# Decoder kernel of one core: in the attention with heads of 16, values of two quads side by side at the head of every second step, four places for transposed probabilities

## Chip, cores and metric

The kernel runs on one core of a Trainium2 chip. The metric is the device time of one execution in microseconds, the median of three runs.

## What is computed

Two decoder layers on x of shape (16, 128, 256) in float32, with a context (16, 128, 128): six blocks, each `x = layernorm(x + block(x))`. They are causal attention (16 heads of 64), a gated mixture of eight experts, a gated feed-forward net with 16 routed experts, attention with a band mask of 8 (16 heads of 16), attention over the context (16 heads of 16), and a mixture with eight experts and a top-1 gate. The change touches the fourth and the fifth, which run as one stage:

```python
attn = softmax(where(mask, q @ k.T * HD ** -0.5, -1e9))   # block 4; block 5 has no mask, keys and values from the context
out = attn @ v                                            # 16 heads of 16
x = layernorm(x + out.reshape(b, n, c) @ Wproj + bproj)
```

## The kernel before

All engines run programs written out by hand, ordered against each other by semaphores. The stage with heads of 16 works on 8 groups G of four sequences: groups 0 to 3 are block 4 (with the mask), groups 4 to 7 block 5. A sequence has 16 heads, taken in 4 quads of 4 heads, so there are 128 quads n, 16 a group. Lists of work give the order of every engine; `n_order` (L1646) gives TensorE's, step by step. In step n TensorE does, in this order:

- `s`, L1883: scores of quad n (behind a product that puts in the mask, L1894, in block 4; L1897 are two products of 256 columns) into one of two banks. It waits until the exponentials of quad n-2 are done, which free the bank.
- `zt`, L1938: two transposes of z of the sequence finished before, in steps n = 4k+1 (lag 9).
- `t`, L1902: four transposes of the probabilities of quad n-2 (L1907).
- `pv`, L1910: values of quad n-3, eight products of 17 columns (four heads, each in two passes) at partitions 0, 32, 64 and 96 of bank 3 (L1921). It waits for the copy of that quad's transposed probabilities to SBUF (`pt_ready`, L1613).
- `zb`, L1926: four transposes back of a sequence's z, in steps 4k+3 (lag 7); `o`, L1946: the output product (L1952), in steps 4k+2 (lag 10).
- a piece of the projections of the next group (`n_fill_of`, L1633): transposes of x in steps 0 and 2 of a group (L1869), key products in steps 4 and 5, query products in 6 and 8, value products in 9, 10, 12 and 14 (L85 to L87, each product as three).

ScalarE (`n_order_scalar`) does in step n: the copy of the transposed probabilities of quad n-2 if that is odd (L2014), the exponentials of quad n (L2037), a copy of z in steps 4k+1 (L2054), a copy of zT in steps 4k (L2058), which waits for `zt` of TensorE's step 4k+1, and the upper half of a projection (L1996). VectorE (`n_order_vector`) does the maximum of quad n (L2140), in steps 4k the division that makes z (L2098, L2100), the copy of the transposed probabilities of quad n-2 if that is even (L2145), pieces of the layer norm (in steps 4k the normalised X, L2118, for which GpSimd makes the reciprocal root) and the lower halves of the projections (L2064, L2077, L2092). SyncE lays out keys and queries by DMA after the scores that read the old ones. The transposed probabilities have two places, `N.PT[:, n % 2]`, filled from two PSUM banks.

Of the kernel before, what the change touches and what calls it, by code (L numbers as in the profile page):

```python
# [16 lines left out]
F32, F32R, BF16, I32 = DT.float32, DT.float32r, DT.bfloat16, DT.int32  # L17
# [4 lines left out]
P = 128  # L22
B, S, D = 16, 128, 256
# [5 lines left out]
QH = 4  # L29
# [60 lines left out]
def program(nc, x_in, ctxT_in, itokT_in, w_a1, w_e1i, w_e1o, w_ffn, w_a4, w_a5, w_e6i, w_e6o,  # L90
# [8 lines left out]
    KB = 1024  # L99
    keep = Region(nc, base, 34 * KB)  # L100
    r3 = Region(nc, keep.end, 16 * KB)
    r1 = Region(nc, r3.end, 64 * KB)
# [29 lines left out]
    ps = nc.alloc_psum_tensor("ps", [P, 8, GT], F32)  # L132


    def pair(region, name, shape):
        return region.place(name + "_h", shape, F32R), region.place(name + "_l", shape, F32R)
# [85 lines left out]
    m = r2.again()  # L222
# [940 lines left out]
    m = r2.again()  # L1163
# [423 lines left out]
    N = Stage()  # L1587
    m = r2.again()
# [10 lines left out]
    N.zT = m.place("nzT", [P, 2, DC, S], F32)  # L1599
    N.rec = m.place("nrec", [P, H], F32)  # L1600
    N.zr = m.place("nzr", [P, 4, S], F32)
    N.PT = m.place("nPT", [P, 2, QH, S], F32)
    N.XT0 = pair(Region(nc, m.at, 8 * KB), "nXT0", [P, DC, GT])
    N.Kc0 = pair(Region(nc, keep.start + B * D * 4, 8 * KB), "nKc0", [P, DC, GT])
    f_last = Region(nc, r1.start + 8 * FU * 4, 4 * KB).place("f3last", [P, GB, D], F32)
# [7 lines left out]
    def pt_ready(n):  # L1613

        return N.s["pt_odd" if n % 2 else "pt_even"], n // 2 + 1

    SB = (0, 1)
    TB, ZB5, EB = (2, 7), 3, 6
# [5 lines left out]
    def n_filled(G, f):  # L1624

        return G * NF + f + 1

    def n_fills(G):
        at = {0: ("x", 0), 2: ("x", 1), 4: ("k", 0), 5: ("k", 1), 6: ("q", 0), 8: ("q", 1),
              9: ("v", 0), 10: ("v", 1), 12: ("v", 2), 14: ("v", 3)}  # L1630
        return {k: (kind, (G, j)) for k, (kind, j) in at.items()}

    def n_fill_of(n):  # L1633

        G, k = divmod(n, NQ)
        return [n_fills(G + 1)[k]] if G + 1 < NGG and k in n_fills(G + 1) else []

    def n_quad(kind, n, lag=0):
        return [(kind, n - lag)] if 0 <= n - lag < NQUADS else []

    def n_seq(kind, n, lag):
        return [(kind, (n - lag) // 4)] if (n - lag) % 4 == 0 and 0 <= (n - lag) // 4 < NSEQS else []
# [3 lines left out]
    def n_order():  # L1646

        order = list(n_fills(0).values())
        for n in range(N_STEPS):
            order += n_quad("s", n) + n_seq("zt", n, 9) + n_quad("t", n, 2) + n_quad("pv", n, 3)  # L1650
            order += n_seq("zb", n, 7) + n_seq("o", n, 10) + n_fill_of(n) + n_following(n)
        return order

# [32 lines left out]
    def n_following(n, later=0):  # L1686

        k = n - (NQUADS - NQ)
        order = [("m" + kind, at.index(k)) for kind, at in (("b", M_B_AT), ("x", M_X_AT), ("l", M_L_AT), ("d", M_D_AT), ("g", M_G_AT)) if k in at]
        blocks = [("mu", M_U_AT.index(k - later))] if k - later in M_U_AT else []  # L1690
        return blocks + order if k == NQ else order + blocks
# [164 lines left out]
    def n_tensor(pe, after, projections):  # L1856
        s = N.s
# [52 lines left out]
        def values(n):  # L1910
            G, k = divmod(n, NQ)
            b, q = divmod(k, 4)
            if q == 0:
                pe.wait_ge(s["g_evac"], n_filled(G, NV + b))
                if n == 0:
                    pe.wait_ge(s["z_zeroed"], 1)
                else:
                    pe.wait_ge(s["zr_ready"], n // 4)
            pe.wait_ge(*pt_ready(n))
            for i in range(QH):  # L1920
                last = nc.tensor.matmul(ps[ZROWS * i:ZROWS * i + ZW, ZB5, q * S:(q + 1) * S], N.V[:, G % 2, b, 4 * q + i, :],  # L1921
                                        N.PT[:, n % 2, i, :], start=True, stop=True)
            if q == 3:
                last.then_inc(s["z_full"], 1)

# [68 lines left out]
    def n_hi(act, kind, i, out, signal, **bias):  # L1994
        act.wait_ge(N.s["g_full"], n_filled(i[0], {"x": 0, "k": NK, "q": NQF}[kind] + i[1]))
        nc.scalar.activation(out, n_bank((kind, i)), ACT.Identity, **bias).then_inc(signal, 1)  # L1996
# [12 lines left out]
    def n_scalar(act, after):  # L2009
        s = N.s  # L2010

        def transposed_p(n):
            act.wait_ge(s["pt_full"], n + 1)
            nc.scalar.activation(N.PT[:, n % 2, :, :].rearrange("p a b -> p (a b)"), ps[:, TB[n % 2], :],  # L2014
                                 ACT.Identity).then_inc(s["pt_odd"], 1)

        act.wait_ge(s["g_evac"], n_filled(0, NQF + 1))
        act.sem_inc(waited_act, 1)
        act.wait_ge(zeroed, 2)
        n_lay_queries(act, 0, 1)  # L2020
        for kind, i in n_order_scalar():
            if kind == "me":
                act.wait_ge(M6.s["step"], 8)
                nc.scalar.activation(M6.ex[:, 0:8, :], M6.lg[:, 0:8, :], ACT.Exp, scale=2.0).then_inc(M6.s["ex_ready"], 1)
            elif kind == "x":
                if i[0] > 0:
                    n_hi(act, kind, i, N.XT[0][:, i[1], :], s["xt_hi"])
            elif kind in ("k", "q"):
                if i[0] > 0:
                    n_hi_qk(act, i[0], kind, i[1])  # L2030
            elif kind == "t":
                if i % 2:
                    transposed_p(i)
            elif kind == "s":
                act.wait_ge(s["s_max"], i + 1)
                for j in range(QH):
                    last = nc.scalar.activation(N.Pr[:, i % 4, j, :], ps[:, SB[i % 2], j * S:(j + 1) * S], ACT.Exp,  # L2037
                                                bias=negm[:, i % 4, j:j + 1])
                last.then_inc(s["p_ready"], 1)
            elif kind == "mx":  # L2040
                if i == DC:
                    for j in range(2):
                        act.wait_ge(N.k_laid[j], NGG * LAID)
                        act.sem_inc(waited_act, 1)
                        act.wait_ge(N.q_laid[j], NGG * LAID)
                        act.sem_inc(waited_act, 1)
                after["x"](i)
            elif kind == "mu":
                after["u"](0, i)
            elif kind == "ze":  # L2050
                act.wait_ge(s["z_full"], i + 1)
                if i > 0:
                    act.wait_ge(s["zb_full"], i)
                nc.scalar.activation(N.zr[:, :, :].rearrange("p a b -> p (a b)"), ps[:, ZB5, :],  # L2054
                                     ACT.Identity).then_inc(s["zr_ready"], 1)
            elif kind == "zt":
                act.wait_ge(s["zt_full"], i + 1)
                nc.scalar.activation(N.zT[:, i % 2, :, :].rearrange("p a b -> p (a b)"), ps[:, EB, 0:D],  # L2058
                                     ACT.Identity).then_inc(s["zt_ready"], 1)
# [21 lines left out]
    def n_vector(v, link, of_ffn, c6, after):  # L2081
        s = N.s
# [40 lines left out]
        for kind, i in n_order_vector():  # L2123
            if kind == "x":
                if i[0] > 0:
                    n_lo_x(v, *i)
            elif kind in ("k", "q"):
                if i[0] > 0:
                    n_lo_qk(v, i[0], kind, i[1])
            elif kind == "v":  # L2130
                value(*i)
                if i[0] == 0:
                    of_ffn[0](i[1])
            elif kind == "fs":
                of_ffn[1]()
            elif kind == "fn":
                of_ffn[2]()
            elif kind == "s":
                v.wait_ge(s["s_full"], i + 1)
                nc.vector.reduce_max(negm[:, i % 4, :], ps[:, SB[i % 2], :].rearrange("p (h k) -> p h k", h=QH), AX.X,  # L2140
                                     negate=True).then_inc(s["s_max"], 1)
            elif kind == "t":
                if i % 2 == 0:
                    v.wait_ge(s["pt_full"], i + 1)
                    nc.vector.tensor_copy(N.PT[:, i % 2, :, :].rearrange("p a b -> p (a b)"), ps[:, TB[i % 2], :]).then_inc(s["pt_even"], 1)  # L2145
            elif kind == "zn":
                normalised(i)
            elif kind == "na":
                norm_a(i)
            elif kind == "ns":  # L2150
                norm_stats(i)
            elif kind == "nb":
                norm_b(i)
            elif kind == "mx":
                mix_transposed_x(v, c6, i)
            elif kind == "ml":
                copy_logits(v, c6, i)
            elif kind == "mg":
                gate_scale(v, c6, 0, i)
            elif kind == "mu":  # L2160
                after["u"](0, i)
            elif kind == "mv":
                v.wait_ge(prep_done, U_PAIR6)
                mix_biases(c6, 0)
# [299 lines left out]
```

## Time and profile before

| | us |
|---|---|
| median of three runs (1538.55 to 1539.8) | 1539.14 |
| profiled execution, its own time | 1538.04 |
| its span, first to last instruction | 1536.2 |
| TensorE busy | 1501.1 (98%) |
| VectorE busy | 989.6 (64%) |
| ScalarE busy | 729.0 (47%) |
| GpSimd busy | 205.7 (13%) |

PE is TensorE's matmul, PEld its weight loads, DVE is VectorE, ACT is ScalarE, POOL is GpSimd. Matmuls overlap in the records, each starting before the one ahead has ended, so their durations (0.27 us and more) add up to more than the time they take; the chain of waits has what each block adds. The stage with heads of 16 runs from 882 to 1164 us.

### The profile page before, as it was taken

Reading aid. Unit: us, or ns where it says so; the run is one execution under the profiler, and the core shown is the slowest. Engines: PE = TensorE matmul, PEld = TensorE weight load, DVE = VectorE, ACT = ScalarE, POOL = GpSimd, SP = SyncE. Lnnn points to the kernel's source line nnn. Section 1 sums busy time; section 2 is a strip of 40 time slices with the busy share of each in tenths; the row PEclk is TensorE's granted clock in tenths of the full one; section 3 lists DMA queues with packets and bytes.
Section 4 is the critical chain, followed back from the end, with each engine's and each line's share of the span. In section 5 each row is a group of like instructions: output and inputs, shape, how many; then the busy total and the mean of one; then the engine's idle time right before and its main releaser. Section 6 shows DMA issues by size and latency. Waiting matters only on the chain.

```text
span 1536.2 us, 28590 instructions
## 1 busy us (share of the span) xinstructions
PE 1501.1 (98%) x11018; PEld 1308.8 (85%) x11018; DVE 989.6 (64%) x2129; ACT 729.0 (47%) x1878; POOL 205.7 (13%) x217
## 2 busy tenths in 40 slices
PE   7999999899999999999899999999999999999997
PEld 7999999799999999988788877777777989999997
DVE  6777777855544455577665577788887464544546
ACT  4666666622222222223233277788885444444443
POOL 2223323310000000000200034122221200000001
PEclk9999999999999999999999999999999999999999
DMA  6000100010010101100000377688760000000001
GB/s 221 1 15 1 43 2 1 29 54 28 26 42 15 52 27 39 34 1 35 1 14 1 58 104 119 83 101 123 116 94 28 15 15 28 28 27 27 28 0 55
DMA packets 43480, 66.50 MB, mean 43 GB/s; under 512 B 4592, under 2 KB 34032, under 8 KB 43248
## 3 DMA queue, kind: packets, MB, share of 16 engines
q1 hardware_dynamic: 42944, 64.70, 20.4%
q8 instruction: 68, 1.11, 0.3%
q10 hardware_dynamic: 432, 0.39, 0.2%
q14 instruction: 36, 0.29, 0.1%
HBM read 36.24 MB, written 2.10 MB: 25 GB/s over the span
## 4 chain that ended last, share of the span: by engine, by line
PE 89%; DVE 7%; ACT 1%; issue 1%; DMA 1%; POOL 0%; DVEq 0%; SPq 0%; ACTq 0%; POOLq 0%
PE ps L85 23%; PE ps L86 23%; PE ps L87 22%; PE ps L1907 3%; PE ps L1921 3%; PE ps L397 2%; PE ps L1952 2%; PE ps L1897 2%; PE ps L422 2%; PE ps L409 2%; PE ps L1935 1%; PE ps L1894 1%; DVE X L1518 1%; PE ps L1943 0%; DMA nQs<-nQc_h 0%
## 5 line engine op out<-in xcount | busy, mean ns | idle before, releaser
L874 ACT ACTIVATE m2hT_h<-ps 128x512 fp32r<-128x512 f32 x128 | 76.7, 599 | 281.3 <-PE ps L87 281.2
L1009 DVE TENSOR_TENSOR m6hT_l<-m6h,m6hT_h 128x512 fp32r<-128x512 f32 x128 | 88.6, 692 | 164.8 <-ACT m6hT_h L872 164.8
L1011 DVE SCALAR_TENSOR_TENSOR m2hT_l<-ps,m2hT_h 128x512 fp32r<-128x512 f32 x128 | 88.4, 691 | 163.4 <-ACT m2hT_h L874 163.4
L871 ACT ACTIVATE m6h<-ps,m6b 128x512 f32<-128x512 f32 x128 | 88.2, 689 | 196.9 <-PE ps L87 193.0
L2037 ACT ACTIVATE nPr<-ps,negm 128x128 f32<-128x128 f32 x512 | 147.2, 384 | 22.6 <-DVE negm L2140 22.0
L87 PE MATMUL ps<-w_h,m6hT_l 128*128 128x256 f32 x512 | 144.4, 282 | 0.0
L85 PE MATMUL ps<-w_h,m6hT_h 128*128 128x256 f32 x512 | 143.5, 280 | 0.6 <-DVE m6hT_l L1009 0.6
L86 PE MATMUL ps<-w_l,m6hT_h 128*128 128x256 f32 x512 | 143.7, 281 | 0.0
L87 PE MATMUL ps<-m2w_h,m2hT_l 128*128 128x256 f32 x448 | 126.8, 283 | 0.0
L86 PE MATMUL ps<-m2w_l,m2hT_h 128*128 128x256 f32 x448 | 126.7, 283 | 0.0
L85 PE MATMUL ps<-m2w_h,m2hT_h 128*128 128x256 f32 x448 | 126.3, 282 | 0.0
L2140 DVE TENSOR_REDUCE negm<-ps 128x4 f32<-128x512 f32 x128 | 88.1, 688 | 38.8 <-PE ps L1897 38.1
L913 POOL TENSOR_TENSOR rstd<-veps,mhalf 128x4 f32<-128x4 f32 (+1 forms) x9 | 10.1, 1121 | 694.4 <-DVE veps L1068 691.3
L85 PE MATMUL ps<-m6XT_h,w_h 128*128 128x512 f32 x256 | 101.5, 396 | 0.6 <-DVE m6hT_l L1009 0.6
L85 PEld LDWEIGHTS ps<-w_h,m6hT_h 128*128 128x128 f32 x512 | 96.4, 188 | 6.5 <-DVE m6hT_l L1009 0.9
L86 PE MATMUL ps<-m6XT_l,w_h 128*128 128x512 f32 x256 | 101.3, 396 | 0.0
L86 PEld LDWEIGHTS ps<-w_l,m6hT_h 128*128 128x128 f32 x512 | 96.4, 188 | 5.5
L87 PE MATMUL ps<-m6XT_h,w_l 128*128 128x512 f32 x256 | 100.5, 393 | 0.0
L475 ACT ACTIVATE wPr<-ps,negm 128x128 f32<-128x128 f32 x256 | 91.0, 383 | 11.6 <-DVE negm L566 11.6
L87 PEld LDWEIGHTS ps<-w_h,m6hT_l 128*128 128x128 f32 x512 | 96.2, 188 | 0.0
L320 POOL TENSOR_TENSOR wPr<-wPr,wrec 128x512 f32<-128x512 f32 x64 | 67.0, 1068 | 170.7 <-DVE wrec L571 170.7
L85 PEld LDWEIGHTS ps<-m2w_h,m2hT_h 128*128 128x128 f32 x448 | 85.5, 191 | 4.8
(325 smaller groups left out, 4326.7 us busy)
## 6 DMA issues: line engine op xcount, KB each, us to landing
nKm<-nKc_h SPq DMA_DIRECT2D x64, 128.0 KB, 4.3
nQs<-nQc_h SPq DMA_DIRECT2D x62, 128.0 KB, 5.7
raw<-in_w_e1i SPq DMA_DIRECT2D x9, 512.0 KB, 3.2
raw<-in_w_e1o SPq DMA_DIRECT2D x9, 512.0 KB, 3.2
raw<-in_w_e6i SPq DMA_DIRECT2D x9, 512.0 KB, 3.3
raw<-in_w_e6o SPq DMA_DIRECT2D x9, 512.0 KB, 3.2
nKm<-nKc_l SPq DMA_DIRECT2D x32, 128.0 KB, 4.9
nQs<-nQc_l SPq DMA_DIRECT2D x31, 128.0 KB, 5.5
```

The lines of the kernel that those rows point to most:

```text
L85: nc.tensor.matmul(out, wh, xh, start=start, stop=False, **kw)
L86: nc.tensor.matmul(out, wh, xl, start=False, stop=False, **kw)
L87: return nc.tensor.matmul(out, wl, xh, start=False, stop=stop, **kw)
L320: nc.gpsimd.tensor_tensor(own, own, scale.unsqueeze(2).broadcast_to([P, QH, S]), ALU.mult).then_inc(s["p_ready"], 1)
L475: last = nc.scalar.activation(W.Pr[:, p % 3, half, j, :], ps[:, WSB[half], j * S:(j + 1) * S], ACT.Exp, bias=negm[:, n % 4, j:j + 1], accu ...
L871: nc.scalar.activation(c.h32[:, u % 2, :], ps[:, u % 2, :], ACT.Gelu, bias=bias)
L874: nc.scalar.activation(c.hT[0][:, ch, :], ps[:, u % 2, :], ACT.Relu).then_inc(c.s["hi_ready"], 1)
L1009: last = nc.vector.tensor_tensor(c.hT[1][:, ch, :], c.h32[:, u % 2, :], c.hT[0][:, ch, :].bitcast(F32), ALU.subtract)
L1011: last = nc.vector.scalar_tensor_tensor(c.hT[1][:, ch, :], ps[:, u % 2, :], 0.0, c.hT[0][:, ch, :].bitcast(F32), ALU.max, ALU.subtract)
L1907: last = nc.tensor.transpose(ps[:, TB[n % 2], i * S:(i + 1) * S], N.Pr[:, n % 4, i, :], ident[:, :])
L2037: last = nc.scalar.activation(N.Pr[:, i % 4, j, :], ps[:, SB[i % 2], j * S:(j + 1) * S], ACT.Exp, bias=negm[:, i % 4, j:j + 1])
L2140: nc.vector.reduce_max(negm[:, i % 4, :], ps[:, SB[i % 2], :].rearrange("p (h k) -> p h k", h=QH), AX.X, negate=True).then_inc(s["s_max"], 1)
```

## The change

TensorE's order is changed. In even steps the values of quads n-4 and n-3 stand next to each other ahead of the scores; in odd steps there are none. An even quad's values come one step later than before, an odd quad's come in the same step, ahead of its scores and transposes. The transposed probabilities get four places of 128x512 each, at another address (44 KB into a region whose contents there are not used at that time); what lies behind the old place keeps its address. The orders of the other engines stay.

```diff
-    N.PT = m.place("nPT", [P, 2, QH, S], F32)
+    N.PT = Region(nc, r1.start + 44 * KB, 8 * KB).place("nPT", [P, 4, QH, S], F32)
+    m.at += 4 * KB
...
         for n in range(N_STEPS):
-            order += n_quad("s", n) + n_seq("zt", n, 9) + n_quad("t", n, 2) + n_quad("pv", n, 3)
+            if n % 2 == 0:
+                order += n_quad("pv", n, 4) + n_quad("pv", n, 3)
+            order += n_quad("s", n) + n_seq("zt", n, 9) + n_quad("t", n, 2)
             order += n_seq("zb", n, 7) + n_seq("o", n, 10) + n_fill_of(n) + n_following(n)
...
                 last = nc.tensor.matmul(ps[ZROWS * i:ZROWS * i + ZW, ZB5, q * S:(q + 1) * S], N.V[:, G % 2, b, 4 * q + i, :],
-                                        N.PT[:, n % 2, i, :], start=True, stop=True)
+                                        N.PT[:, n % 4, i, :], start=True, stop=True)
...
-            nc.scalar.activation(N.PT[:, n % 2, :, :].rearrange("p a b -> p (a b)"), ps[:, TB[n % 2], :],
+            nc.scalar.activation(N.PT[:, n % 4, :, :].rearrange("p a b -> p (a b)"), ps[:, TB[n % 2], :],
                                  ACT.Identity).then_inc(s["pt_odd"], 1)
...
-                    nc.vector.tensor_copy(N.PT[:, i % 2, :, :].rearrange("p a b -> p (a b)"), ps[:, TB[i % 2], :]).then_inc(s["pt_even"], 1)
+                    nc.vector.tensor_copy(N.PT[:, i % 4, :, :].rearrange("p a b -> p (a b)"), ps[:, TB[i % 2], :]).then_inc(s["pt_even"], 1)
```

## Rows read from the trace of the kernel before

**Rows 1.** Busy us by stretch: length, PE, PEld, DVE, ACT, POOL; clock, DMA, GB/s.
```profile
1061.50:1064.57 3.07, 3.07 (x37) 2.31 (x35) 3.00 (x7) 2.81 (x9) 1.75 (x2) 1.00 1.03 154
1064.57:1068.69 4.12, 4.12 (x42) 3.21 (x41) 3.69 (x8) 4.12 (x15) 0.79 (x2) 1.00 1.17 124
1068.69:1072.76 4.07, 4.07 (x38) 3.03 (x37) 3.59 (x8) 3.66 (x13) 0.00 (x0) 1.00 1.17 132
1077.82:1082.24 4.42, 4.42 (x42) 3.40 (x40) 3.48 (x8) 3.19 (x10) 1.92 (x1) 1.00 1.07 145
1086.28:1089.34 3.06, 3.06 (x36) 2.27 (x34) 2.99 (x7) 2.74 (x9) 0.00 (x0) 1.00 1.00 148
918.17:921.55 3.38, 3.38 (x39) 2.56 (x37) 3.20 (x7) 2.73 (x10) 0.00 (x0) 1.00 1.06 140
926.11:932.01 5.90, 5.90 (x46) 4.19 (x45) 3.58 (x7) 3.82 (x13) 0.00 (x0) 1.00 1.10 179
947.56:951.27 3.71, 3.71 (x40) 2.86 (x39) 3.64 (x6) 2.41 (x8) 3.35 (x2) 1.00 0.46 51
```

**Rows 2.** Waits from 888 to 1160 us: who for whom, us, times, longest.
```profile
PEld ps L1921 <- issue: 20.3, 121, 0.2
...
PEld ps L1921 <- ACT nPT L2014: 0.7, 4, 0.2
```

**Rows 3.** Chain of waits in block 5, from step 80: start us, us, what.
```profile
1061.27 0.23 PE ps L1897 x2
1061.50 0.44 PE ps L1907 x4
1061.94 0.34 PE ps L1921 x8
1062.29 0.58 PE ps L1869 x4
...
1063.11 0.24 PE ps L1943 x2
...
1064.13 0.44 PE ps L1897 x2
...
1065.35 1.06 PE ps L1952 x4
...
1067.87 0.59 PE ps L1935 x4
...
1069.47 0.43 PE ps L85
...
1070.14 0.23 PE ps L87
```

**Rows 4.** Chain of waits in block 4, steps 29 to 33.
```profile
949.24 0.23 PE ps L1894
...
950.71 0.32 PE ps L1894
...
958.05 2.33 DVE X L2118
```

**Rows 5.** ScalarE's timeline, steps 80 and 81: start us, us, instruction.
```profile
1062.27 1.14 ACT L2037 ACTIVATE nPr<-ps,negm 128x128 f32<-128x128 f32 x4 [0.26 <-DVE negm L2140]
1063.38 0.39 ACT L2058 ACTIVATE nzT<-ps 128x256 f32<-128x256 f32 x1
1063.67 0.59 ACT L1996 ACTIVATE f3XT_h<-ps 128x512 fp32r<-128x512 f32 x1
1064.14 0.60 ACT L2014 ACTIVATE nPT<-ps 128x512 f32<-128x512 f32 x1
```

**Rows 6.** VectorE's timeline, steps 80 and 81.
```profile
1061.54 0.69 DVE L2140 TENSOR_REDUCE negm<-ps 128x4 f32<-128x512 f32 x1 [0.25 <-PE ps L1897]
...
1062.43 0.42 DVE L2100 TENSOR_TENSOR nz<-ps,nrec 128x256 f32<-128x256 f32 x1
```

**Rows 7.** Chain of waits at step 113, where the z transposes wait for VectorE.
```profile
1126.19 0.44 DVE nz L2100
1126.62 0.04 issue
1126.67 0.44 PE ps L1943 x2
```

## Prediction

> **What bounds the kernel now.** I read the busy table by stretches first, cut into half rounds of two steps in the part with heads of 16 (882 to 1164 us). TensorE is busy for the whole of every stretch, VectorE and ScalarE for nine tenths or more of some (3.00 and 2.81 of 3.07 us) [rows 1]. So TensorE sets the pace, and two others are close behind. Then the table of waits: TensorE hardly waits for anybody in this stretch; what stands ahead of its weight loads for the values, L1921, is "issue", 20.3 us in 121 stops, 0.17 us each, against 0.7 us for the probabilities that ScalarE copies [rows 2]. Then the chain of waits, in which TensorE's blocks stand end to end, so the length of a piece is what that block adds to the time [rows 3]. The reader is to see that a block behind a block of values is longer than the same block elsewhere: four transposes 0.58 or 0.59 instead of 0.44, a projection product 0.43 instead of 0.23, scores 0.44 instead of 0.24 [rows 3]; the mask product 0.32 instead of 0.23 [rows 4]. The values are the only products with 17 columns at four places of the array, so entering them and leaving them costs something that belongs to neither neighbour: 0.17 in, and 0.09 to 0.21 out. Last the ScalarE and VectorE timelines around one step, to see when the operands that the moved block needs are ready [rows 5, 6].
>
> **The change, part by part.** Before, step n holds scores s(n), transposes of probabilities t(n-2), values pv(n-3), then the z transposes, the output product and a projection. After, pv(n-4) and pv(n-3) stand ahead of s(n) in even steps. No instruction is added or removed: 128 blocks of values become 64 pairs.
>
> Gross gain. A lone block takes 0.34 [rows 3]. The second of a pair has no entry; it is two passes of 128 columns, and a transpose of 128 columns takes a quarter of 0.44, 0.11, so 0.22; no row shows a pair, so I take 0.23, between 0.21 and 0.34 (nothing shared at all). One exit of two falls away as well. For the four steps from s(80) to s(84), counted from the end of one s block to the end of another: the first half (a step divisible by 4 and the next) had 0.44+0.34+0.58+0.24+0.24+0.44+0.34+0.44 = 3.06 (t, pv, x, s, zT, t, pv, s; the trace has 3.07), and has 0.44+0.44+0.24+0.24+0.44+0.57+0.44 = 2.81 after, with the pair at 0.34+0.23. The second half, 4.12 before, loses one block's 0.34 and the exits 0.20 (output product) and 0.15 (z back) against 0.57-0.34+0.21 that the pair brings: 3.87 [rows 1, 3]. With a mask, where s behind a pair costs 0.32+0.23 [rows 4], a half gains 0.25 to 0.40. Over 64 pairs some 17 us if nobody waits (10 us with 0.34 for the second quad).
>
> The Trainium skill, "TensorEngine Tiling (Array Packing)", Key Properties, says that changing the tiling mode drains TensorE, and the trace agrees with it by the 0.17 and the exits [rows 2, 3]. By that rule alone the change saves a drain per pair and the kernel is faster by the gross gain; it is the first rival below.
>
> New waits. In a pair, pv(n-3) is an odd quad, and its probabilities are copied by ScalarE (L2014) after t(n-3) of the step before. Until now s(n) and t(n-2) ran between that transpose and pv(n-3); now nothing but the pair's first block and the tail of step n-1 does. Queued behind that waiting block on TensorE stands s(n), and behind s(n) the maximum and the exponentials of quad n. In a first half the copy is late, and I follow it from the end of s(80), which is 1061.50, as zero:
> - VectorE takes the maximum at 0.04, the reciprocal and the product that gives z, which ends at 1.35 [rows 6]. Step 81 has the transposes of that z ahead of t(79). Now that pv(77) is gone from step 80, TensorE is at them at 0.44 (t) + 0.44 (x) + 0.24 (s) = 1.12, so it waits until 1.38; and after such a wait they take 0.44 from 0.04 behind the product's end [rows 7], to 1.83, and t(79) ends at 2.27.
> - ScalarE has the exponentials from 0.77 on [rows 5], then the copy of zT at 1.87, the eviction of x 0.29 later, and the copy of quad 79 another 0.47 later (the spacings of the three rows), at about 2.63, ending at 3.23.
> - pv(79) begins 0.03 later and, with nothing of it overlapped, takes about 0.41 (0.34 and what a block's start overlaps with its forerunner), to 3.67; then s(82) 0.44, to 4.11. Before it was at 3.07 [rows 1]. So this half becomes 1.04 longer, not 0.25 shorter.
> - Without an eviction in between the copy starts as t(n-3) ends, at 2.31, and s ends at 3.79; before 3.06 [rows 1]: 0.73 longer.
> - With long projections: the half with two key products, 4.07 before, comes to 4.14 (+0.07); with a query and a value product, 4.42 before, copy at 3.19 to 3.79, comes to 4.67 (+0.25) [rows 1].
> - Second halves: t(n-3) is followed by the four z transposes, the copy is ready some 0.07 after the pair wants it: each is 0.2 shorter (0.27 with a mask).
>
> Sum for one group of 16 steps of the second attention: 1.04+0.07+0.25+0.73 - 4 x 0.2 = +1.3 us. Three such groups, +3.9. First attention: the mask makes every s 0.23 longer, so more of the copy is hidden: x half +0.85 (3.38 to 4.23), key half -0.40 (from 5.90), query half -0.2, value half +0.20 (from 3.71), second halves 4 x -0.27: -0.6 a group, three groups -1.8 [rows 1]. The fourth, which projects for the second attention, +0.3. The last group has no projections but pieces of the mixture: 0.73 and 1.04 and twice some 0.25, less 0.8: +1.5. Together +3.9 us: some 17 saved, some 21 of new waits. A stall of 2.3 us at 958 to 960, where VectorE waits for X with TensorE behind it [rows 4], is set by GpSimd's work and would eat what the first two groups save: I put +0.6 for it, half of what they save.
>
> The other edits: four places for transposed probabilities in place of two, at another address. The copies write as many bytes; at two places pv(n-4) and pv(n-3) would have blocked t(n-2); with four nothing waits for them. So they cost nothing and need no cover. The earlier values of quads 3 modulo 4 (by s and t, 0.9 us) let ScalarE copy z sooner; nobody on the chain waits for it in a group, so 0, at best a few tenths a group. No DMA queue is crossed: keys and queries are laid out after s_full, which moves with s by at most 1 us, and they have a whole half group of time.
>
> The profiled execution's span is 1536.2 us, its own time 1538.04, the median of the runs shown 1539.14. So 1538.04 + 4.5 = 1542.5, and 1.1 for the median: 1543.6.
>
> **Rivals.**
> 1. The pair brings its gain, since the copies are in time: for it speaks that TensorE is the bound and waits for nobody today [rows 1, 2]. Against it, that the copy of quad 79 ended in the trace only at 1064.74 [rows 5], when s(82) was already done (1064.57) [rows 3]: the new order asks for it before that. All gain, no waits: 1539.1-17 = 1522; with half of the waits, 1533.
> 2. Gain and waits cancel within 3 us: the z product or the copies come some 0.1 us sooner a half than I put them (32 halves, 3 us). 1540.
> 3. Slower by much more, a ring instead of a stall: copy of quad n-3, second block of the pair, s(n), maximum, exponentials, copy of quad n-1. Its length is 0.41+0.44+0.04+0.69+0.04+1.14+0.6, 3.4 us for two steps [rows 3, 5, 6], and with ScalarE's other work on it (zT, an eviction, z: 0.3 to 1.2) 3.7 to 4.6, where two steps last on average (3.07+4.12)/2 = 3.6 [rows 1]. From the point at which ScalarE's extra work on the ring is over 0.6 us it is the bound in all pairs, then also second halves gain nothing: 1544 + 32 x 0.2 = 1550.
> 4. The change doesn't do what it says: the second block pays an entry too. The gross gain then falls from 17 to 10 and the second halves lose their gain: 1549.
>
> **How the numbers follow.** The forecast, a net loss of 3 to 8 us, 0.52; rival 1 0.20; rival 2 0.18; rivals 3 and 4 together 0.10. A measurement tells a difference of 0.2%, 3.1 us, from none. Faster by over 0.2%: rival 1, 0.20. Within it: rival 2 and a lower part of the forecast, 0.24. Slower: 0.56. The range goes from 1531 (waits not quite half of what I count) to 1551 (rivals 3 and 4). For the likeliest case alone it is 1540 to 1548.
>
> **What would show it.** In the profile after: stops of "issue" ahead of L1921 fall from 121 to about 64; no z transpose or projection is lengthened by an exit any more, only L1894 and L1897. L1921 waits for ScalarE's copy (L2014) some 15 us in 30 to 50 stops instead of 0.7, and the z transposes L1943 for VectorE's nz, 3 to 5 us. Steps divisible by 4 and their next get longer, the others shorter; a group of the second attention grows by 1.3 us, one of the first shrinks by half a microsecond. If L1921 has few waits for L2014 in the second attention, the prediction is wrong in its main step. If they are there and the time is the same, the second block is cheaper than 0.23.

## The result and the profile after

The changed kernel takes 1547.36 us (median of 5 runs, 1545.44 to 1548.58) against 1539.8 before (5 runs): a ratio of 1.0049, 95% interval 1.0038 to 1.0061, so 7.6 us slower. The forecast was 1543.6, some 4.5 slower.

The profiled execution took 1548.16 with a span of 1546.3, 10.1 us more than the span before. 2.0 of these lie ahead of the stage: the first scores end at 884.36 instead of 882.39. That is the queries' first layout by DMA, before any changed instruction; over the profiles of all ten other kernels of this study that moment lies between 881.8 and 884.5. 8.1 us lie in the stage itself, and nothing behind it (381.6 us from the last scores to the end in both). So the stage's 8.1 stands for the 7.6 of the medians.

Busy time by stretch in the kernel after, the same halves of a round as [rows 1] (length, PE, PEld, DVE, ACT, POOL; clock, DMA, GB/s):

```profile
1065.20:1069.35 4.15, 3.18 (x37) 2.32 (x35) 3.40 (x7) 3.52 (x13) 1.37 (x2) 1.00 1.11 144
1069.35:1073.30 3.95, 3.95 (x42) 3.23 (x41) 3.43 (x7) 3.74 (x12) 0.79 (x2) 1.00 1.16 128
1073.30:1077.53 4.23, 4.12 (x38) 2.90 (x37) 3.55 (x7) 3.60 (x13) 0.00 (x0) 1.00 1.13 162
1082.44:1087.12 4.68, 4.28 (x41) 3.39 (x40) 3.55 (x7) 3.61 (x13) 1.55 (x1) 1.00 1.14 137
1091.18:1095.00 3.82, 3.10 (x36) 2.24 (x34) 3.13 (x7) 3.01 (x11) 0.00 (x0) 1.00 0.74 81
920.22:924.48 4.26, 3.50 (x38) 2.59 (x37) 3.40 (x7) 3.50 (x13) 0.00 (x0) 1.00 1.14 137
928.78:934.24 5.46, 5.46 (x46) 4.21 (x45) 3.58 (x7) 4.03 (x13) 0.00 (x0) 1.00 1.09 213
949.01:952.94 3.93, 3.59 (x40) 2.83 (x39) 3.86 (x6) 2.10 (x7) 3.59 (x2) 1.00 0.43 48
```

TensorE, busy for the whole of every half before, now is idle for 0.97 of 4.15 us in the first. Lengths by pairs of steps, in us:

| half (block) | before | forecast | after |
|---|---|---|---|
| with x (5) | 3.07 | 4.11 | 4.15 |
| with keys (5) | 4.07 | 4.14 | 4.23 |
| with query and value (5) | 4.42 | 4.67 | 4.68 |
| with value (5) | 3.06 | 3.79 | 3.82 |
| second half with x (5) | 4.12 | 3.92 | 3.95 |
| with x (4) | 3.38 | 4.23 | 4.26 |
| with keys (4) | 5.90 | 5.50 | 5.46 |
| with value (4) | 3.71 | 3.91 | 3.93 |

The waits, from 888 to 1170 us (who for whom, us, times, longest), against [rows 2]:

```profile
PEld ps L1924 <- ACT nPT L2017: 22.5, 51, 1.0
...
PEld ps L1924 <- issue: 11.0, 55, 0.5
PE ps L1924 <- ACT nPT L2017: 9.7, 20, 0.7
...
PEld ps L1946 <- DVE nz L2103: 8.4, 17, 0.9
```

(The lines of the program moved by three: L1924 was L1921, L2017 was L2014, L1946 was L1943.) The entries ("issue") fell from 121 to 55, and ScalarE's copies, waited for 4 times for 0.7 us before, are waited for 51 times for 22.5 by weight loads. (A line with PE for the products behind those loads is in part the same wait once more, so the two aren't added.) The chain of waits, from the end of s(80), against [rows 3]:

```profile
1064.77 0.44 PE ps L1900 x2
...
1065.24 0.70 DVE negm L2143
...
1065.96 1.14 ACT nPr L2040 x4
1067.11 0.36 ACT nzT L2061
1067.47 0.49 ACT f3XT_h L1999
1067.96 0.50 ACT nPT L2017
...
1068.50 0.41 PE ps L1924 x8
1068.91 0.43 PE ps L1900 x2
...
1069.79 0.86 PE ps L1955 x4
...
1072.20 0.66 PE ps L1924 x16
```

In the first half the chain no longer runs through TensorE. It leaves it at the end of s(80), goes through the maximum, the exponentials of quad 80, the copy of zT, the eviction of x and the copy of quad 79, and comes back at pv(79), with s(82) behind that. The output product behind the transposes takes 0.86, where it took 1.06 behind the values [rows 3]: the exit is saved. Where nothing is late, a pair takes 0.56 (L1924 x16 at 896.57 and elsewhere), here 0.66, since the copy of quad 81 is 0.1 late.

### The profile page after: what moved, and what is told of

It is laid out like the page before. It is cut to its first block, busy times and chain, and to the rows that moved or that the text cites. A ratio compares the mean times of both kernels' runs of the same rounds, so it can differ in the third digit from the quotient of the medians.

```text
span 1546.3 us, 28590 instructions
## 1 busy us (share of the span) xinstructions
PE 1493.3 (97%) x11018; PEld 1309.1 (85%) x11018; DVE 990.0 (64%) x2129; ACT 730.0 (47%) x1878; POOL 205.4 (13%) x217
## 4 chain that ended last, share of the span: by engine, by line
PE 85%; DVE 8%; ACT 4%; issue 1%; DMA 1%; POOL 0%; DVEq 0%; SPq 0%; ACTq 0%; POOLq 0%
PE ps L85 22%; PE ps L86 22%; PE ps L87 22%; PE ps L1910 2%; PE ps L1924 2%; PE ps L1900 2%; PE ps L397 2%; PE ps L422 2%; PE ps L409 2%; PE ps L1955 2%; PE ps L1897 1%; DVE negm L2143 1%; ACT nPr L2040 1%; PE ps L1938 1%; ACT nPT L2017 1%
## 5 line engine op out<-in xcount | busy, mean ns | idle before, releaser
L913 POOL TENSOR_TENSOR rstd<-veps,mhalf 128x4 f32<-128x4 f32 (+1 forms) x9 | 10.1, 1120 | 694.5 <-DVE veps L1068 691.3
```

## Experiments

All were run on the chip beside the kernel before. Their stage times are read from the ends of the second product of each s; "group" is 16 steps.

**Places only.** Undoes the order and keeps the places:

```diff
-            if n % 2 == 0:
-                order += n_quad("pv", n, 4) + n_quad("pv", n, 3)
-            order += n_quad("s", n) + n_seq("zt", n, 9) + n_quad("t", n, 2)
+            order += n_quad("s", n) + n_seq("zt", n, 9) + n_quad("t", n, 2) + n_quad("pv", n, 3)
```

> Four places for the transposed probabilities, at the new address, but TensorE's old order. Theory A (the time comes from the new order alone, by odd quads whose copy is late at the pair): as before, 1539.8 us within 1. Rival B (the new address or the places themselves cost something, 7.6 us of it): 1547.

1539.9 us against 1539.08 (ratio 1.0008, 0.9999 to 1.0017). The groups of block 5 are the same to 0.01 us (31.87 against 31.88). By the interval the places and their address cost 2.6 us at most, and the trace shows no cost of theirs: the loss is the order's.

**The pair behind t(n-2).**

```diff
-            if n % 2 == 0:
-                order += n_quad("pv", n, 4) + n_quad("pv", n, 3)
             order += n_quad("s", n) + n_seq("zt", n, 9) + n_quad("t", n, 2)
+            if n % 2 == 0:
+                order += n_quad("pv", n, 4) + n_quad("pv", n, 3)
```

> The same pairs in the same even steps, but behind the transposes t(n-2), where the lone block stood, and not ahead of the scores. Theory A: scores and transposes (0.7 to 0.9 us) are again between the transposes of the odd quad and its values and hide the copy, so the saved entries and exits (64 x 0.27 = 17 us) stay, less some 0.25 us in about 16 halves where the z transposes now come before z is ready: 1527 to 1530 us. Rival C (a pair as such saves little, its second block is dear, or the exit into what follows is): 1537 to 1540. Rival D (VectorE and ScalarE set the pace as soon as TensorE gets faster): 1535 to 1540 with waits spread over all blocks.

1523.74 us, ratio 0.9899 (0.9884 to 0.9914): 15.3 us less than before and 23.6 less than the changed kernel. The stage takes 258.1 us against 272.3 and 280.3, a group of block 4 35.73 against 37.93, of block 5 29.77 against 31.88. Its chain of waits from t(78) of step 80 on stays on TensorE:

```profile
1052.10 0.44 PE ps L1910 x4
1052.54 0.56 PE ps L1924 x16
1053.10 0.59 PE ps L1872 x4
1053.69 0.23 PE ps L1900 x2
1053.92 0.22 PE ps L1946 x2
1054.14 0.44 PE ps L1910 x4
...
1055.26 0.75 PE ps L1924 x16
```

t, pair, x, s, the z transposes, t, s: 2.71 us, where the changed kernel takes 4.15. A pair costs the same 0.56 where its copies are in time (the next one, at 1055.26, takes 0.75), and the waits for ScalarE's copy are down to 1.1 us in 4 stops. It is even faster than theory A had it (1527 to 1530): I had charged some 4 us for z transposes that come too early, but here the pair still stands between the scores and them, and they wait 0.8 us in all. Rivals C and D fall: pairs save what they seemed to, and VectorE and ScalarE follow.

**ScalarE copies the quad first.** In ScalarE's list, in even steps:

```diff
-            order += n_quad("t", n, 2) + (later if n == NQUADS - 1 else []) + n_quad("s", n)
+            order += (later if n == NQUADS - 1 else []) + n_quad("s", n)
...
-            order += n_seq("ze", n, 5) + n_seq("zt", n, 8) + n_fill_of(n) + (later if n < NQUADS - 1 else [])
+            order += n_seq("ze", n, 5) + (n_quad("t", n, 1) if n % 2 == 0 else []) + n_seq("zt", n, 8)
+            order += n_fill_of(n) + (later if n < NQUADS - 1 else [])
```

> The changed kernel, with one thing moved on ScalarE: the copy of an odd quad's transposed probabilities stands ahead of the copy of zT and of the eviction of the projection of the step before, instead of behind them. Theory A: halves with an x eviction shrink by the 0.3 us that this queue costs (block 5: 4.14 to 3.82, block 4: 4.26 to 3.94), query halves by some 0.2, value halves stay (there z on VectorE sets the time): some 4 us less, 1543 to 1544. Rival E (the copy is late only because its transposes are, behind z): no change, 1547.

1547.42 us, ratio 1.0058 (1.0044 to 1.0072): no gain, as rival E had it, but for another reason. The halves with x do shrink by what theory A said, and another half grows:

```profile
1063.94:1067.75 3.81, 3.17 (x36) 2.31 (x35) 2.89 (x7) 2.76 (x10) 1.36 (x2) 1.00 1.09 143
...
1085.43:1090.10 4.67, 3.96 (x41) 3.27 (x40) 4.01 (x9) 4.13 (x14) 0.79 (x2) 1.00 0.47 98
```

The first is 3.81 instead of 4.15 (block 4: 3.94 instead of 4.26), so ScalarE's queue is what held the copy there. The second, steps 90 and 91, is 4.67 instead of 4.07, and the same half grows by 0.45 to 0.60 in four groups. Its chain shows why:

```profile
1084.42 0.38 ACT nzT L2062
1084.80 0.58 ACT nQc_h L2000
...
1085.41 0.75 DVE nQc_l L2081
1086.16 0.60 DVE negm L2144
1086.76 0.60 DVE nPT L2149
...
1088.02 0.32 DVE nV L2096
...
1088.47 0.63 PE ps L1939 x4
```

The query's upper half on ScalarE is later by a copy, VectorE's lower half waits for it with the next maximum and the value eviction queued behind, and the transposes back of z, L1939, wait for that eviction to free their bank. What the first half gained, the second gave back: such a group takes 33.86 us against 33.66.

**And z transposed behind the probabilities.** The run before, and on TensorE:

```diff
-            order += n_quad("s", n) + n_seq("zt", n, 9) + n_quad("t", n, 2)
+            order += n_quad("s", n) + n_quad("t", n, 2) + n_seq("zt", n, 9)
```

> As the run before it, and on TensorE the transposes of z stand behind the transposes of the probabilities and not ahead of them. Theory A: now neither ScalarE's queue nor z on VectorE holds up the copy; x halves go from 4.14 to about 3.3 in block 5 and from 4.26 to 3.4 in block 4, value halves in block 5 from 3.82 to 3.2: some 12 us less than the changed kernel, 1535 us. It keeps one wait of 0.2 to 0.3 us a first half, since a copy (0.6 us) is longer than what is left between t and the pair, so it stays above the pair behind t. Rival E: as theory A, as it takes away z's hold too. Rival F (a ring through maximum and exponentials sets the two steps, whatever the copy does): above 1543.

1540.9 us, ratio 1.001 (1.0001 to 1.0019). The half with x in block 5 is 3.30 (expected 3.3), in block 4 3.43 (3.4), the value half of block 5 3.30 (3.2). It is 6.5 us below the changed kernel and not 12: the halves of steps 90 and 91 keep their loss (4.63), which is some 2.1 us in four groups; where the rest of the forecast gain stayed was not followed. Here the values are still at the head: with z and the queue out of the way the pair still waits for ScalarE's copies (40 stops, 10.6 us) and some of VectorE's (12 stops, 4.3 us), but the loss is nearly gone. Rival F, a ring that no order of the copy could shorten, falls.

**Only the pairs of steps divisible by 4 at the head.**

```diff
-            if n % 2 == 0:
-                order += n_quad("pv", n, 4) + n_quad("pv", n, 3)
-            order += n_quad("s", n) + n_seq("zt", n, 9) + n_quad("t", n, 2)
+            pair = n_quad("pv", n, 4) + n_quad("pv", n, 3) if n % 2 == 0 else []
+            order += (pair if n % 4 == 0 else []) + n_quad("s", n) + n_seq("zt", n, 9) + n_quad("t", n, 2) + (pair if n % 4 == 2 else [])
```

> The pairs of steps divisible by 4 stay at the head, ahead of the scores, where the changed kernel's halves were shorter; the pairs of the other even steps stand behind the transposes t(n-2). Theory A (all of the loss is in the halves whose pair at the head waits for a copy that z and ScalarE's queue hold up): the gain of pairs returns, less about 0.25 us a round where the z transposes come too early: block 4 some 2 us a group under the kernel before, block 5 some 1.2, 11 us in all, 1528 us. Rival G (the place ahead of the scores is bad in itself, in every even step): half of the loss stays, 1535 to 1540.

1535.63 us, ratio 0.997 (0.9959 to 0.9981). That is 5 us less than before where theory A had 11. In block 4 one group does what it said (36.16 us against 37.93, -1.8, with -2 expected), but the four together are down by 5.1 and not 8. Block 5 doesn't: 31.70 against 31.88, -0.2 where -1.2 was expected, and its last group is 3.2 us longer (32.57 against 29.38). Of these 1.8 are in its last step, from 1148.1 us on, where TensorE's granted clock is 0.50 (1.2 GHz). The half of steps 82 and 83 takes 5.15 where the blocks add up to 5.0, and its chain is ScalarE's:

```profile
1056.43 1.14 ACT nPr L2039 x4
1057.58 0.36 ACT nzT L2060
1057.93 0.49 ACT f3XT_h L1998
1058.42 0.18 ACT nPT L2016
...
1061.95 0.50 ACT nPT L2016
...
1062.49 0.41 PE ps L1923 x8
```

So the head is a poor place in steps divisible by 4 as well, as soon as the waits before it are gone: the second halves of the changed kernel had their copies in time only because the first halves had let ScalarE catch up. Of rival G, that the place is bad in itself, that much is right, for block 5, and its time of 1535 to 1540 is the one measured.

**A single block at the head of every step.**

```diff
-            if n % 2 == 0:
-                order += n_quad("pv", n, 4) + n_quad("pv", n, 3)
-            order += n_quad("s", n) + n_seq("zt", n, 9) + n_quad("t", n, 2)
+            order += n_quad("pv", n, 3) + n_quad("s", n) + n_seq("zt", n, 9) + n_quad("t", n, 2)
```

> No pairs: the values of quad n-3 alone stand ahead of the scores in every step, four places as in the changed kernel. This doubles the suspected cost (each copy, VectorE's too, now has only one step's tail to hide in) and drops the saved entries. Theory A: a round of four steps with x in block 5 goes from 7.19 us to about 9.5 (first half 5.0, second 4.5), block 4 a little less; 60 us or more over the kernel before, 1595 to 1605. If the place ahead of the scores were nearly free (rival C), it would be 1540 to 1550.

1604.24 us, ratio 1.0419 (1.0402 to 1.0435), as expected. The round with x in block 5 takes 5.38 and 4.49 us, against 3.07 and 4.12. Both engines' copies are now waited for: 36.1 us for ScalarE's in 52 stops and 26.3 for VectorE's in 25 (weight loads alone). With twice the exposed copies and no pair to save anything, the cost of the place comes out at 64 us. It is not simply twice that of the changed kernel: half of it, 32 us, less the pair's 14, would be 18 us, and 8 were measured. Part of the 64 is the clock. In this profile the granted clock is 0.50 (1.2 GHz) for 27.3 us of the stage, against 3.4 in the kernel before. As an estimate, products at half speed lose at most half of the difference, 12 us.

**All four quads of a sequence side by side.** Behind t in every fourth step, with eight places:

```diff
-            if n % 2 == 0:
-                order += n_quad("pv", n, 4) + n_quad("pv", n, 3)
             order += n_quad("s", n) + n_seq("zt", n, 9) + n_quad("t", n, 2)
+            if n % 4 == 2:
+                order += n_quad("pv", n, 6) + n_quad("pv", n, 5) + n_quad("pv", n, 4) + n_quad("pv", n, 3)
```

> The pair behind t(n-2), carried on: all four quads of a sequence side by side, behind the transposes of every fourth step, with eight places. Theory A (what costs is each entry and each exit, and the copies are covered by scores and transposes): one entry and one exit less in four steps, 0.3 us x 32 = 9 us under the pair behind t: 1514 to 1516. Rival D (VectorE and ScalarE set the pace once TensorE is faster, or a stretch of 1 us of values starves them): 1520 to 1526.

1528.09 us, ratio 0.9915 (0.9901 to 0.9929): slower than the pairs behind t. That is rival D's side, and above its range too (1520 to 1526). The fourfold block itself takes 1.00 us against 2 x 0.56, but in block 4 a group gains only 0.36 (35.37), and in block 5 it loses 1.0 (30.76). From the chain of waits in block 4:

```profile
920.16 0.34 PE ps L1897
920.50 0.23 PE ps L1900 x2
920.74 0.39 PE ps L1946 x2
```

With no values left in steps 4k, TensorE is early at the transposes of z (0.39 instead of 0.22) and at the mask of the scores ahead of them (0.34 instead of 0.21). The pair had filled that gap. Whether this is what the fourfold block loses, the next run tests.

**z transposed later, with four quads and with pairs behind t.** The edit of the z transposes as above, on these two kernels:

> Four quads side by side behind t, as in the run before, and the transposes of z behind the transposes of the probabilities in the steps 4k+1. Theory A: what took the gain of the fourfold block was the wait for z (VectorE's maximum, reciprocal and product, 1.35 us from the end of s, where TensorE is after 0.9 to 1.1); with t first it has other work, 0.25 us a round in block 4, some of it in block 5: 5 to 8 us less, 1520 to 1523. Rival D (ScalarE and VectorE set the pace in block 5): block 4 gains 0.25 a round, block 5 nothing, 1524 to 1526.

> The pair behind t(n-2), and the transposes of z behind the transposes of the probabilities. Theory A: in the pair behind t the z transposes wait only 0.8 us in all (there the pair stands between scores and z), so there is nothing to get: 1523 to 1524 us, the same as without.

1527.92 us with four quads (0.9925, 0.9911 to 0.9938): no difference that can be told from 1528.09; a group of block 4 gains 0.09, of block 5 0.1. Both expectations missed, theory A's 5 to 8 us and rival D's 1.0 a group of block 4: the transposes of z that come too early are not what costs the fourfold block its gain, and what does stays open. And 1528.92 with pairs (0.9928, 0.9915 to 0.9942), where nothing was expected: 5 us slower than the pairs behind t. Its chain, at step 81:

```profile
1056.73 0.44 PE ps L1911 x4
1057.17 0.23 PE ps L1947 x2
...
1057.42 0.39 ACT nzT L2062
1057.81 0.22 ACT f3XT_h L2000
...
1058.18 0.61 ACT nPT L2018
...
1058.84 0.41 PE ps L1925 x8
```

ScalarE's list has the copy of zT and the eviction ahead of the copy of the quad. Transposing z 0.44 us later delays all three, and the pair meets a late copy again (14 stops, 6.2 us). Here too the copy is late by ScalarE's order, not by its own length. The version to keep is the pair behind t(n-2).

## Why the prediction was right, and where it was off

**The bound and the gross gain** were right. An entry is 0.12 to 0.17 us and an exit 0.09 to 0.2; a pair measures 0.56 where I had 0.57, and put where it waits for nothing it brings 14.2 us in the stage. I had 17, with the last group, which has no projections (29.17 against 29.38), counted like the others.

**The new waits** were right in place, and in these halves in size: the halves with x at 4.11 against 4.15, with value at 3.79 against 3.82, with query at 4.67 against 4.68. The half with z as its latest operand is shown as well (chain at 1091.22 to 1093.03: maximum, reciprocal, z, transposes). In the half with x the step is another than the one forecast. I had zT's copy wait for the transposes of z. They end at 1067.05 and the exponentials ahead of the copy on ScalarE at 1067.10, so ScalarE's own list held it, by 0.05 us; that both came out at the same time is luck. Two signs were undersized in sum: the weight loads of the values wait 22.5 us in 51 stops for ScalarE's copy (forecast: some 15 in 30 to 50), those of the z transposes 8.4 us for VectorE (3 to 5).

**The terms that were mis-sized** turn the forecast of +4.5 into +8.1 in the stage.

- Three groups of block 5: +3.9 forecast, 1.8+1.8+2.1 = +5.7 measured. A key half was put at +0.07 and is +0.17: the key's eviction starts 0.57 ahead of the copy, that of x 0.48 (forecast spacing 0.47). The second half of steps 90 and 91 was put at -0.2 and is +0.02: there the transposes back of z wait for a value eviction (VectorE, 1089.02 to 1089.41) to free their bank, a wait that I hadn't looked for. In the third group that eviction is later still, and the half takes 4.39 instead of 4.07.
- The last group: +1.5 forecast, +2.4 measured. Its halves from steps 120 and 124 were put at +0.25 each and are +0.76 and +0.56. In both the chain goes through VectorE's maximum, z and copy of the even quad to an eviction for the mixture behind them (L995 at 1152.25, L939 at 1160.85), and TensorE's work for the mixture, which stands ahead of the pair, waits for it.
- The fourth: +0.3 forecast, +0.5 measured.
- Groups 0 to 2: -1.2 forecast after the deduction for the stall, -0.55 measured. In these is +1.3 at steps 2 and 3, where the first pair of the stage stands.

**A term left out: the clock at the start of the stage.** These +1.3 are 0.67 of waiting for the copy of quad 1, 0.07 of a block that starts behind a wait, and 0.60 of clock. Step 3, from the chains of waits, in the kernel before:

```profile
887.52 0.26 PE ps L1897 x2
887.78 0.44 PE ps L1907 x4
```

and after:

```profile
889.49 0.43 PE ps L1900 x2
889.91 0.87 PE ps L1910 x4
890.80 0.61 ACT nPT L2017
```

In the kernel before TensorE's granted clock is 0.50 (1.2 GHz) from 884.0 to 887.4, in the one after from 884.5 to 891.4, and 1.00 (2.4 GHz) behind that. In both TensorE had stood idle for the queries' layout ahead of that: 2.3 us up to 881.8 before, 3.4 us up to 883.7 after. The kernel with the places only has 3.4 us at half clock here, like the one before. Of the nine kernels with a new order eight have 6.8 us or more, and the one with only second halves at the head has 3.4. What decides it wasn't tested. The prediction put nothing for the clock.

**The stall at 958** had its cause in the right engine and by the wrong path. I wrote that VectorE waits for X there, set by GpSimd's work. The one operand of X that GpSimd makes, the reciprocal root, had been ready since 954.9. VectorE did not wait to start; the instruction itself took long beside a product of GpSimd, as the last section shows. The +0.6 put for it is near the half in question (steps 34 and 35: +0.27 instead of -0.27), for a reason that I hadn't seen.

**Rivals.** The first (all gain) is what the pair behind t does: it belongs to another place, not to this change. The second (1540, no difference) is ruled out by the interval. The third was half right: two steps do run in a ring through maximum, exponentials and copy, but in the first three groups of block 5 only in halves that end in steps 4k+2, since only there ScalarE's list puts zT and an eviction ahead of the copy; after them it has slack to catch up. The run with only second halves at the head shows that ring appear in block 5 when this slack is gone. The fourth (a second entry inside the pair) is refuted by the pair itself: 0.56 where nothing is late, so its second block takes 0.22, against 0.34 for one with an entry.

## What to carry to other kernels

Grouping like products to save entries and exits works. But for each member of the group, look up which other engine delivers its operand and what that engine's list has ahead of it. The place in the order decides more than the grouping (here -15 us in one place, +8 in another). Put the group behind work that already waits for the same engine's earlier result, so that an independent stretch covers the copy. And when a list of one engine is reordered, follow the operand that gets later: putting ScalarE's copy first gave back in another half what it gained, and z transposed later cost 5 us where the pair was already in its good place.

## What the runs showed of the hardware that was not expected

VectorE's normalised X (L2118), 0.40 us in the median, took 2.41 us at 957.97, and it ended 0.15 us behind a product of GpSimd on other data (from the timelines of the kernel before):

```profile
957.97 2.41 DVE L2118 TENSOR_SCALAR X<-nr,mv,rstd 128x256 f32<-128x256 f32 x1
```

```profile
957.86 2.37 POOL L717 TENSOR_TENSOR w_l<-raw,w_h 128x1024 fp32r<-128x1024 f32 x1
```

At 949.42 it took 1.72 beside the same product (948.62 to 950.99). In the profiles of the kernel before, the one after and the pair behind t this instruction took over 0.43 us twelve times in the stage, and each time it ended 0.14 to 0.16 us behind an instruction of GpSimd that it overlapped. The Trainium skill, "SBUF — State Buffer", section "SBUF: two separate sides", says that VectorE in a two-port mode and GpSimd share a pair of ports under an exclusive lock, held for a whole instruction. These twelve cases agree with it, though no profile shows the mode or the lock. In the kernel after, X is on record as starting 0.05 us ahead of the product (959.50 and 959.55) and was held all the same.

The cost here: some 0.6 us in the kernel before (steps 34 and 35 take 5.18 against 4.55 in the group ahead) and 1.2 us after it (5.45 against 4.30). With the pair behind t that X starts at 955.81, beside the last 0.62 us of the GpSimd instruction ahead of the product, and takes 0.76; the two steps take 4.28 in both groups.
